# The sentence stage as later lags of the perceiver's pipeline, and later input transposes in the attention stages

**Trace summary.** The page is one execution under the profiler, slowest core; times in us unless marked ns, Lnnn a source line. Parts: engine busy times, 40 slices in busy tenths (PEclk is TensorE's granted clock), DMA queues, the critical chain, the costliest instruction groups (busy, mean ns, idle before and its releaser), DMA issues. The chain is left out here.

```text
span 1075.5 us, 22901 instructions
## 1 busy us (share of the span) xinstructions
PE 889.9 (83%) x7680; PEld 659.1 (61%) x7681; DVE 555.1 (52%) x1351; ACT 387.3 (36%) x1094; POOL 227.9 (21%) x347
## 2 busy tenths in 40 slices
PE   4888838999998709999994899999956999996487
PEld 2444416777776708999994677777733566664264
DVE  3999954554543614344341455545424777764322
ACT  1344413444343401212210243333323676664511
POOL 2666631000000450000001211111012323230100
PEclk9999968999999558999998899999977999998655
DMA  4894021000000021111123200000000000000001
GB/s 166 292 376 150 15 65 53 13 8 7 11 4 2 2 78 40 35 34 39 34 68 89 50 12 12 14 10 5 1 15 8 8 12 8 11 0 1 0 30 49
DMA packets 40026, 49.10 MB, mean 46 GB/s; under 512 B 6884, under 2 KB 34812, under 8 KB 39976
## 3 DMA queue, kind: packets, MB, share of 16 engines
q1 hardware_dynamic: 36472, 39.46, 11.3%
q0 software_dynamic: 2640, 7.21, 2.0%
q10 hardware_dynamic: 864, 1.77, 0.5%
HBM read 36.07 MB, written 12.34 MB: 45 GB/s over the span
## 5 line engine op out<-in xcount | busy, mean ns | idle before, releaser
L766 DVE TENSOR_REDUCE a_smax<-a_p_s 128x4 f32<-128x512 f32 x128 | 82.0, 684 | 63.8 <-PE a_p_s L889 63.8
L774 DVE TENSOR_SCALAR a_q_t<-a_p_q,constants,a_q_bias 128x128 f32<-128x128 f32 x128 | 43.8, 405 | 98.7 <-PE a_p_q L831 98.7
L706 ACT ACTIVATE a_prob<-a_p_s 128x512 f32<-128x512 f32 x128 | 66.1, 602 | 67.6 <-PE a_p_s L938 67.6
L1267 PEld LDWEIGHTS e_p_h<-e_xs_t,e_w_now 128*128 128x128 f32 x736 | 87.8, 196 | 2.0 <-issue 0.9
L1267 PE MATMUL e_p_h<-e_xs_t,e_w_now 128*128 128x128 f32 x736 | 88.0, 279 | 0.5 <-ACT e_xs_t L1184 0.5
L1253 PE MATMUL e_p_y<-w,e_hidden_t 128*128 x368 | 83.2, 379 | 0.0
L1253 PEld LDWEIGHTS e_p_y<-w,e_hidden_t 128*128 128x128 f32 x368 | 68.1, 190 | 8.6
L1189 ACT ACTIVATE e_hidden_t<-e_p_h,e_b_now 128x128 f32<-128x128 f32 x92 | 26.3, 368 | 112.3 <-PE e_p_h L1267 112.3
L170 POOL TENSOR_SCALAR a_rstd<-a_mv 128x1 f32<-128x1 f32 x32 | 6.1, 190 | 279.1 <-DVE a_mv L789 279.1
L1205 DVE TENSOR_SCALAR e_hidden_t<-e_p_h,e_b_now 128x128 f32<-128x128 f32 x92 | 25.9, 345 | 73.8 <-PE e_p_h L1267 73.8
L1357 POOL TENSOR_TENSOR p_norm<-p_norm,constants 128x12 f32<-128x12 f32 x16 | 37.1, 2320 | 117.3 <-DVE p_norm L1496 117.3
(11 more groups left out here) (273 smaller groups left out, 1979.5 us busy)
## 6 DMA issues: line engine op xcount, KB each, us to landing
w<-in_w_w SPq DMA_DIRECT2D x16, 1024.0 KB, 12.2
tokens_by_expert<-l_zero SPq DMA_DIRECT2D x23, 128.0 KB, 3.6
e_xs<-tokens_by_expert SPq DMA_DIRECT2D x23, 128.0 KB, 2.0
experts_output<-e_y POOLq DMA_DIRECT2D x23, 128.0 KB, 2.0
x<-in_x_seq SPq DMA_DIRECT2D x4, 512.0 KB, 5.4
x_by_sequence<-x SPq DMA_DIRECT2D x16, 128.0 KB, 1.7
x<-x_by_sequence SPq DMA_DIRECT2D x4, 512.0 KB, 6.3
out<-s_result SPq DMA_DIRECT2D x16, 128.0 KB, 1.7
```

The lines of the kernel that those rows point to most:

```text
L706: nc.scalar.activation(prob[:, i, :], p_s[i][:], ACT.Exp).then_inc(exp_ready, 1)
L766: nc.vector.tensor_reduce(smax[:, i, 0:4], halves(p_s[i][:]), AX.X, ALU.max).then_inc(max_ready, 1)
L774: t = nc.vector.tensor_scalar(q_t[:, half, parity], p_q[:, half * P:(half + 1) * P], k.const("parity")[:, parity:parity + 1], q_bias[:, ha ...
L1267: t = nc.tensor.matmul(o, w1_now[:, s, i, j * P:(j + 1) * P], xs_t[:, i, :], start=i == 0, stop=i == KD - 1)
```

**Starting point.**

| what | before |
|---|---|
| time, median of 3 | 1080.66 us (1078.72 to 1082.16) |
| profiled execution: its time / its span | 1077.12 / 1075.5 us |
| granted TensorE clock over the span | 0.90 |
| TensorE (PE) busy | 889.9 us, 83% |
| VectorE (DVE) busy | 555.1 us, 52% |
| ScalarE (ACT) busy | 387.3 us, 36% |
| GpSimd (POOL) busy | 227.9 us, 21% |

**Task.**

```python
x = x + linear_attention(layernorm(x)); x = x + cross_attention(layernorm(x), ctx, 16 heads of 16)
x = x + moe(layernorm(x), top 1 of 8);  x = x + window_attention(layernorm(x), 16 heads of 16)
x = x + perceiver_attention(ctx, layernorm(x), mask, 4 heads of 64)
x = x + sentence_ffn(x)

def sentence_ffn(x, ln_g, ln_b, bn_g, bn_b, bn_mean, bn_var, Wr, br, W_down, b_down, W_up, b_up):
    z = (x - mu) * rsqrt(var + EPS) * ln_g + ln_b
    z_sent = mean(z, axis=1)                     # over the 128 positions of a sentence
    z_bn = (z_sent - bn_mean) * rsqrt(bn_var + EPS) * bn_g + bn_b
    probs = softmax(z_bn @ Wr + br); idx = argmax(probs); gate = probs[idx]
    h = relu(z @ W_down[idx] + b_down[idx])      # 256 -> 64
    y = h @ W_up[idx] + b_up[idx]                # 64 -> 256
    return y * gate
```

**Change tried.** The function of the sentence stage is gone. Its work becomes lags 5 to 8 of the perceiver's pipeline: lag 5 normalises (z), lag 6 transposes z into a half of the bank p_in and sums it, lag 7 computes logits and choice of one sentence, lag 8 runs the two expert products and the store. The batch normalised sentence vector is broadcast to 128 columns, so that the logits and the choice stand on all partitions; the chosen expert is read into a register by VectorE, which copies its down weights and bias, and by TensorE. The down product writes the hidden values transposed, so their own transpose is gone; the biases are part of the weight tiles. The reciprocal root of VectorE's statistics is taken for both norms in one GpSimd operation of three columns. The p_k bank now also holds logits and the result of the up product, and waits guard it. In the attention stages the transposes of the next inputs stand behind those of att, ahead of the wait for att_t; ScalarE copies v1 before att_t.

```diff
...
-                    act.wait_ge(att_t_ready, n + 1)
-                    after(act, o_ready, n)
-                    nc.scalar.copy(att_t[:], halves(p_q[:, 0:D])).then_inc(att_t_copied, 1)
                 if st.has(2):
                     n = st.n(2)
                     act.wait_ge(v_ready, n + 1)
                     after(act, pv_ready, n)
                     nc.scalar.copy(v1[:, :, 0:HD], p_kv[:, 0:D].rearrange("p (h c) -> p h c", c=HD)).then_inc(
                         v_copied, 1)
+                if st.has(3):
+                    n = st.n(3)
+                    act.wait_ge(att_t_ready, n + 1)
+                    after(act, o_ready, n)
+                    nc.scalar.copy(att_t[:], halves(p_q[:, 0:D])).then_inc(att_t_copied, 1)
...
-                if st.has(1):
-                    n, s = st.n(1), st.slot(1)
-                    pe.wait_ge(xn_ready, n + 1)
-                    after(pe, in_copied, n)
-                    for c in range(KD):
...
+                if st.has(1):
+                    n, s = st.n(1), st.slot(1)
+                    pe.wait_ge(xn_ready, n + 1)
+                    after(pe, in_copied, n)
+                    for c in range(KD):
+                        t = nc.tensor.transpose(p_in[:, c * P:(c + 1) * P], xn[:, s, c * P:(c + 1) * P],
+                                                k.const("ident"))
+                    if cross:
+                        pe.wait_ge(token_loaded[s], 16 * (st.use(1) + 1))
+                        nc.tensor.transpose(p_in[:, 2 * P:3 * P], token[:, s, 0:P], k.const("ident"))
+                        t = nc.tensor.transpose(p_in[0:C - P, 3 * P:4 * P], token[:, s, P:C], k.const("ident"))
+                    t.then_inc(in_ready, 1)
+                if st.has(3):
+                    n = st.n(3)
                     pe.wait_ge(att_t_copied, n + 1)
                     o = p_pv[:, 0:D]
...
+                    nc.gpsimd.memset(hidden_t[:], 1.0).then_inc(one_set, 1)
+                if st.has(7):
+                    n = st.n(7)
+
+                    if st.starts(7):
+                        pool.wait_ge(bn_steps, 4)
+                    pool.wait_ge(zt_copied, n + 1)
+                    pool.nop(nofuse=True)
+                    nc.gpsimd.tensor_tensor(z_scaled[:], z_sum[:, st.slot(7), :],
+                                            bn_gain[:], ALU.mult).then_inc(z_scaled_ready, 1)
+                    after(pool, logits_ready, n)
+                    hold(pool, z_scaled_ready, n + 1)
+                    nc.gpsimd.tensor_tensor(z_bn[:], z_scaled[:].unsqueeze(2).to_broadcast([P, KD, P]),
+                                            bn_shift[:].unsqueeze(2).to_broadcast([P, KD, P]), ALU.add).then_inc(
+                        z_bn_ready, 1)
...
+                if st.has(7):
+                    n = st.n(7)
+
+                    after(pool, y_ready, n - 1)
+                    hold(pool, choice_ready, n + 1)
+                    nc.gpsimd.tensor_scalar(expert_i[:, st.slot(7):st.slot(7) + 1], choice_of[:], -1.0, float(E), ALU.mult,
+                                            ALU.add).then_inc(expert_ready, 1)
                 if st.has(1):
                     n = st.n(1)
 
                     pool.wait_ge(ss_ready, n + 1)
                     nc.gpsimd.tensor_tensor(norm[:], norm[:], k.const("root"), ALU.pow).then_inc(norm_steps, 1)
 
...
-                    act.wait_ge(proj_ready, 3 * n + 3)
+                if st.has(6):
+                    act.wait_ge(zt_ready, st.n(6) + 1)
+                    act.nop(nofuse=True)
+                    z_turned(0)
+                if st.has(1):
+                    act.wait_ge(proj_ready, 3 * st.n(1) + 3)
                     square_of(2, p_c)
+                if st.has(8):
+                    n, s = st.n(8), st.slot(8)
+                    if st.starts(8):
+                        act.wait_ge(one_set, 1)
+                    act.wait_ge(h_ready, n + 1)
+                    after(act, y_ready, n - 1)
+                    nc.scalar.activation(hidden_t[0:F1, s, :], p_pv[0:F1, D:D + P], ACT.Relu,
+                                         bias=down_now[0:F1, KD * F1:KD * F1 + 1]).then_inc(relu_ready, 1)
                 if st.has(3):
                     n = st.n(3)
                     for i in range(2):
                         act.wait_ge(pt_ready, 2 * n + i + 1)
                         after(act, pv_ready, n)
                         nc.scalar.copy(prob_t[:, i, :], p_s[:, i, :]).then_inc(pt_copied, 1)
-
-            pipeline(act, N, 4, work)
+                if st.has(6):
+                    z_turned(1).then_inc(zt_copied, 1)
+                if st.has(7):
+                    n = st.n(7)
+                    act.wait_ge(shifted_ready, n + 1)
+                    after(act, gate_ready, n)
+                    nc.scalar.activation(shifted[:], shifted[:], ACT.Exp, accum_out=total[:]).then_inc(total_ready, 1)
+
...
+                if st.has(5):
+                    hold(dve, x_ready, st.n(5) + 1)
+                    t = nc.vector.bn_stats(stats[:, 1, :], row(k.x, st.n(5)))
...
+                if st.has(8):
+                    n, s = st.n(8), st.slot(8)
+                    dve.wait_ge(total_ready, n + 1)
+                    dve.wait_ge(expert_ready, n + 1)
+                    nc.vector.reciprocal(gate[:, s:s + 1], total[:]).then_inc(gate_ready, 1)
+                    e = dve.value_load(expert_i[0:1, s:s + 1], min_val=0, max_val=E - 1)
+                    after(dve, relu_ready, n)
+                    dve.nop(nofuse=True)
+                    nc.vector.tensor_copy(down_now[:], down[:, bass.ds(e, 1), :].rearrange("p a n -> p (a n)")
+                                          ).then_inc(down_ready, 1)
                 if st.has(3):
                     normalised(0)
                     normalised(1)
-                if st.has(5):
-
-                    n = st.n(5)
-                    hold(dve, x_ready, n + 1)
-                    nc.vector.bn_stats(row(k.stats, n), row(k.x, n))
+                if st.has(7):
+                    n = st.n(7)
+                    dve.wait_ge(logits_ready, n + 1)
+                    nc.vector.tensor_reduce(best[:], p_k[:, 0:E], AX.X, ALU.max).then_inc(best_ready, 1)
+                    dve.wait_ge(best_ready, n + 1)
+                    nc.vector.scalar_tensor_tensor(out=score[:], in0=p_k[:, 0:E], scalar=best[:, 0:1],
+                                                   in1=k.const("backward"), op0=ALU.is_ge, op1=ALU.mult).then_inc(
+                        score_ready, 1)
+                    after(dve, total_ready, n)
+                    nc.vector.tensor_scalar(shifted[:], p_k[:, 0:E], best[:, 0:1], None, ALU.subtract).then_inc(
+                        shifted_ready, 1)
+                    dve.wait_ge(score_ready, n + 1)
+                    after(dve, expert_ready, n)
+                    nc.vector.tensor_reduce(choice_of[:], score[:], AX.X, ALU.max).then_inc(choice_ready, 1)
                 if st.has(1):
                     n = st.n(1)
                     dve.wait_ge(sq_ready, 3 * n + 3)
+                    if st.has(8):
+                        dve.wait_ge(y_ready, st.n(8) + 1)
                     nc.vector.tensor_tensor(row(k.x, n), p_k[:, D:2 * D], row(k.x, n), ALU.add).then_inc(x_ready, 1)
-
-            pipeline(dve, N, 5, work)
+                if st.has(8):
+                    n, s = st.n(8), st.slot(8)
+                    dve.wait_ge(y_ready, n + 1)
+                    dve.wait_ge(gate_ready, n + 1)
+                    after(dve, stored[s], 16 * st.use(8))
+                    nc.vector.scalar_tensor_tensor(out=result[:, s, :], in0=p_k[:, 0:D], scalar=gate[:, s:s + 1],
+                                                   in1=row(k.x, n), op0=ALU.mult, op1=ALU.add).then_inc(out_ready, 1)
+
...
+                def p_k_free():
+                    after(pe, x_ready, min(st.n(4), N) if isinstance(st.pair, int) else st.n(4))
+                    after(pe, out_ready, st.n(8))
+
...
+                if st.has(6):
+                    n, s = st.n(6), st.slot(6)
+                    pe.wait_ge(z_ready, n + 1)
+                    if st.has(1):
+                        pe.wait_ge(in_copied, 2 * st.n(1) + 2)
+                    after(pe, zt_copied, n)
+                    nc.tensor.transpose(p_in[:, 0:P], z[:, s, 0:P], ident)
+                    nc.tensor.transpose(p_in[:, P:2 * P], z[:, s, P:D], ident).then_inc(zt_ready, 1)
+                if st.has(1):
+                    n = st.n(1)
                     after(pe, qkt_copied, n)
                     project(p_q[:, 0:D], 0, wq)
+                if st.has(7):
+                    n = st.n(7)
+                    if st.starts(7):
+                        pe.wait_ge(k.loaded["ws"], 48)
+                    if st.has(2):
+                        pe.wait_ge(qkt_copied, st.n(2) + 1)
+                    p_k_free()
+                    pe.wait_ge(z_bn_ready, n + 1)
```

(164 more changed lines are left out.)

196 lines of the change are left out of this document (1 added, 195 removed).

**Predicted.** TensorE was taken to bound the perceiver; in the sentence stage engines waited in turn. From 1080.7 us, 30 for the exchange (77.5 less 48) and 10 for the attentions gave 1040 us, between 1020 and 1062.

**Effect.** The kernel now needs 1.1% less time.

| what | before | after |
|---|---|---|
| time, median of 4 | 1081.41 us | 1069.82 us (1069.53 to 1070.85) |
| ratio, 95% interval | | 0.9894 [0.9874, 0.9914] |
| span of the profiled execution | 1075.5 us | 1068.2 us |
| perceiver | 201 us | 251.2 us |
| rest, sentence stage or its last lags | 77.5 us | 23.6 us |

The account below looks back on a forecast made before the run.

Parts of the forecast that it names:

- Turning the sentence stage into later lags of the perceiver: End of the kernel: removes the 77.5 us sentence stage and adds 48 us of perceiver steps, a gain of about 30 us.
- What bounds the perceiver: Perceiver, 797 to 998 us: TensorE is busy 171 of 201 us, with 0.6 us waiting for VectorE in a 10.65 us step.
- The full step: Perceiver steps with all lags: 10.65 to 13.7 us, TensorE about 2.6 and VectorE some 2.5 us more; eight steps, +24 us.
- The prediction's own way to a slower kernel: Perceiver: waits land on the VectorE and root loop, 17 us a step, 25 us tail, 1095 us total; slower given 0.03.
- The steps around: Perceiver steps 5 to 7 and the four steps in which it drains anyway: 8 us more.
- The tail: Four new steps behind the draining perceiver, each a bare latency chain of about 4 us: 16 us more.
- The attention stages: Moved transposes fill TensorE's wait for the att_t copy: 0.4 us a tile in cross attention, 0.2 in the other; 10 us.
- Keys and queries are ready in time at the old place: Both attentions: moving the transposes leaves no new wait at their old place, supporting the 10 us gain.

**Why the prediction was wrong.**

**The main cause.** Turning the sentence stage into later lags of the perceiver was to give 30 us and gave 4: the kernel with the attention part alone took 1073.8 us and the whole change 1069.82. In the new perceiver SyncE issues, in each step, the load of the context tokens first and then the store of the finished tile (lag 8). The store waits for VectorE's result, which is the last thing of the step, and so the next step's load is issued only when that step has begun: VectorE waited 15.0 us for it in seven steps, and TensorE 22.5 us for VectorE's product of q and k with their inverse norms (the qk product), which stands behind that wait. With each store moved one lag later in SyncE's program, so that the load goes out a step early, and nothing else changed, the kernel took 1046.98 us in place of 1069.82, and seven full steps 90.6 us in place of 114.7.

**How these 24.1 us divide.** About 14.5 are the wait for the load, and 9.6 the clock: TensorE stood idle for 3.0 to 3.5 us ahead of the transposes of the qk product, and behind five of these seven gaps its clock was at the lower level for a while, so that four projection products of 1.88 us took 3.25 to 3.50. With 48 unread matmuls in that gap and the load still late, the seven steps took 105.1 us at a granted clock of 1.00, which is the 9.6; the 14.5 are the remainder, and the trace has the waits for the load at 14.4 us in that kernel.

The Trainium skill's page "Perfetto Trace Analysis", section "DMA Optimizations", says that it may make sense, above all where there are loops, to give the loads to one engine that can issue DMAs and the stores to another. No run here used a second engine; for one engine with both, the traces show 2.0 to 2.5 us of waiting a step where the load stood behind that step's late store, and none once it went out a step early. The Trainium skill's page "Perfetto Trace Analysis", section "Matmul Optimizations", says that the matmul engine scales its power with its utilization, so that matmuls should run back to back in batches; the trace agrees, with the four projection products at 1.88 us behind each gap that 48 matmuls filled and at 3.25 to 3.50 behind five of the seven idle ones.

**What bounds the perceiver.** It was said that TensorE bounds it, with only 0.6 us of waiting in a step of 10.65. That held before. With lag 8, TensorE waited 3.0 to 3.5 us a step for VectorE's qk product, and VectorE for the load.

**The full step.** This is the step that failed: "I take a full step from 10.65 to 13.7 us". Eight steps took 15.4, then 15.0 to 17.1, and the last 12.3 us, 126.9 us in all, 42 more than at 10.6; the forecast had 24 more. The sum for it had terms for TensorE's and VectorE's work and for the chain through VectorE and the root, and none for SyncE's program, into which the diff put the late store ahead of the next load. The work itself had been priced too high: with the load early the step takes 12.9 us, TensorE's work per step grew by 1.9 us and VectorE's by 1.3, where 2.6 and 2.5 had been taken. A small part of this is that the up product's two matmuls overlap, and the forecast added their durations: the pair takes 0.59 us at the upper clock, not 0.7. The prediction's own way to a slower kernel had a step of 17 us because new waits land on the loop through VectorE and GpSimd's root. The length was reached, but not in that way: with the load early, that chain and the root stay in place, and the step is 12.9.

**The steps around.** Said: 8 us more for the steps in which the lags 5 to 7 have joined and the four in which the perceiver drains. Read: the draining ones took about 5 more, and the stretch from the last attention tile to the first full step about 6 more. 3 of these 6 fall in one early step, in which VectorE waited 3.2 us for the set-up of the batch norm on GpSimd, which the forecast had no term for. 11 in place of 8: near in size, in part by another cause.

**The tail.** Said: 16 us for the sentence work of the last four tiles behind the perceiver, four bare steps of 4 us. It took 23.6: the results of the last four tiles came 6.5, 4.7, 4.7 and 4.4 us apart, and 3.5 us follow with the last store. The term was too small by 7.6 us.

**The attention stages.** Said: 10 us for the later input transposes. With the attention part alone the kernel took 1073.8 against 1080.5 us, 6.7 us less. The steady steps gave a little more than was said, 0.56 us a tile in the cross attention and 0.25 in the other, for 0.4 and 0.2. But 2.8 us were given back at the start of the cross attention: TensorE waits 0.76 us ahead of the first scores, for 0.18 before, and its clock rises 16 us after the stage's first transposes in place of 6. Why it rises later stays open; in the kernel before it had risen ahead of the transposes that were then moved. "Keys and queries are ready in time at the old place" held in the steady steps and not in the first.

**The sum.** The forecast was some 30 us too low: by its terms about 18 lie in the full steps, 7.6 in the tail, 3 in the attention stages and 3 in the steps around. With the load early, the terms come out near it: the perceiver 227.6 us where 231 were expected (199.0 and 32 more), the tail 23.6 for 16, the attention 6.7 for 10; 1047 us where 1040 was forecast. That this is so near is in part luck, as the full step was priced too high and the tail and the attention stages too low.

**What to carry to other kernels.**

When a stage is folded into another's pipeline, list every in-order program that it joins, those of the engines that only issue DMAs too: ask of each wait that comes in what stands behind it. A load that had a step of slack loses it all when a store that waits for the end of the step is put ahead of it. And price an idle gap on TensorE twice, as its own length and as the slower products that may follow: here 14.5 us of late load brought 9.6 us of low clock with them.

**What the hardware showed.**

- Seven idle gaps of 3.0 to 3.5 us on TensorE, one a step, were followed by a low clock in five steps and not in two: the four projection products behind them took 1.88 us behind the first gap (3.42 us) and the last (3.03), and 3.25 to 3.50 behind the other five. With 1.28 us of unread matmuls at the start of each gap and 1.9 to 2.9 us of idle time left, they took 2.73 to 3.52 in six of seven steps; with 2.84 us of such matmuls and at most 0.6 us left, 1.88 in all seven.
- 20 bfloat16 matmuls of 128 columns with unchanged operands took 1.28 us and 48 took 2.84, about 0.06 us each, although the trace has 0.10 us for the weight load of each.
- The register load on VectorE, with the copy that depends on it, cost little: 3.1 us of idle time ahead of the copy in eight of sixteen cases, none of them longer than 0.4 us.
